# Reordering the work around the ends of the head pairs in a fused attention and mixture-of-experts kernel on eight cores

## The chip, the cores and the metric

One Trainium2 chip, all 8 cores, each with the same program on its own 256 query rows; no core talks to another. The metric is the device time in microseconds of the slowest core. The kernel before takes 289.05 us, the median of 3 runs (288.38 to 289.66).

## What is computed

One layer over 2048 tokens of width 128. The normalised rows go through attention with 16 heads of 64, and, beside it, through a mixture of 8 experts (each token takes 2, up to a capacity); both are added to the input.

```python
q, k, v = split(xn @ w_qkv.T)                  # 16 heads of 64
q = q * cos + rotate_half(q) * sin + fenc      # the same for k
attn = softmax(q @ k.T / 8)
x = x + (attn @ v) @ w_out.T + b_out + moe(xn)
```

## The kernel before

Each core holds its 256 queries and goes over all 2048 keys. Heads are taken in 8 pairs (the two heads lie in the upper and lower 64 partitions), and a pair's 16 key blocks in 8 turns of two, so there are 64 turns, 0 to 63; pair p has turns 8p to 8p + 7. In turn t:

- **S** (the scores): TensorE adds four products per block into `scores_at`: high queries by high keys, low queries by high keys, high queries by low keys, and the negated row maximum (`mq`) through a constant matrix. There is one `scores_at`, so S of a turn waits for the exponential of the turn before. ScalarE then takes the exponential of 128x1024 into `probs`, and GpSimd adds it to `sums` (L332); in a few of the last turns VectorE does.
- **O** (the values): every second turn, for two turns, products of `probs` with `v` into `oT`.

In the same turns the next pair is made ready:

- `kk` p c: key chunk c (512 keys) of pair p. Three products into one of two `k_bank`s, then on VectorE (L871 to L877) its product with the sines (`k_sin`, which four transfers of the SyncE queue turn into `k_turn`), with the cosines, and the addition of `fenc`.
- `kf`: VectorE adds `k_turn` (L884), ScalarE casts the high part `kh` (L700). `kl`: VectorE takes the low part (L890), after which the bank is free for the chunk after next.
- `mx` p c i h: a product of 128 queries with 512 high keys into a bank of the `ring`, and VectorE's maximum over it (L904, two heads at a time).
- `me`: behind the last maxima, VectorE reduces them to `mneg` (L909), and ScalarE widens that to 128 columns (`mwide`, two copies, L719). `mq`: TensorE turns `mwide` by two products with the identity, ScalarE casts the result (L726). S of the next pair's first turn waits for that cast.
- `qp`, `qs`, `qh`, `ql`: the queries' product, their sum on GpSimd, high cast on ScalarE (L713), low part on GpSimd.
- `v` g s: value blocks, three products per block (L415), one cast on ScalarE (L732; in the last group two instructions per block, L734 and L735). `fe` c: a chunk of `fenc`, one product and one copy, in pair 0 alone.
- `ct`, `ex`: near the end, the experts' capacity count (four small products) and the experts' output (`ex` i j), with VectorE's work on them (L815 to L822, L928).

Every product goes through one helper, so all are L415; rows are told apart by tile names. The ring has three banks, filled in program order; a fill waits until the fill three places ahead of it has been read. The order of everything is one list: `make_plan` puts each event into a turn, in one of three parts (`rows`, `cols`, `full`), and a turn's events are issued in that order by all engines, each taking those that concern it, strictly one after the other:

```python
        plan[t] = rows.get(t, []) + cols.get(t, []) + full.get(t, [])
```

An engine therefore waits at the first event of its own that isn't ready, and all behind it waits too. What comes ahead of turn 0 is the fixed list `START`, which stays as it is.

Of the kernel before, what the change touches and what calls it, by code (L numbers as in the profile page):

```python
# [18 lines left out]
PAIRS = HEADS // 2  # L19
# [4 lines left out]
CHUNKS = N // CHUNK  # L24
# [13 lines left out]
TURNS = BLOCKS // TURN  # L38
ALL = PAIRS * TURNS
# [35 lines left out]
def mx_events(p, c, i):  # L75
    return [("mx", p, c, i, h) for h in range(2)]
# [20 lines left out]
LEFT_AT, FIRST_LEFT_AT = (-8, -6, -4, -2), (-7, -6, -4, -2)  # L97
# [5 lines left out]
MAX_TURNED_AT = -1  # L103
# [2 lines left out]
VALUES_AT = 1 - TURNS  # L106
DEN_AT, PROJ_AT = TURNS + 2, TURNS + 3
EXPERT_AT = {("gh",): 44, ("gl",): 44, ("lt",): 56, ("rank", 0): 56, ("rank", 1): 56,
             ("hd",): 57, ("rank", 2): 57, ("rank", 3): 57, ("ct",): 59, ("ex", 0, 0): 59, ("ex", 0, 1): 61, ("ex", 1, 0): 61, ("ex", 1, 1): 61}


def make_plan():

    rows, cols, full = {}, {}, {}

    def at(part, t, *ev):
        if ev not in START:
            part.setdefault(t, []).append(ev)

    for p in range(1, PAIRS):  # L120
        b = TURNS * p
        for c in range(CHUNKS):
            at(full, b + (WAVES_AT, FIRST_WAVES_AT)[p == 1][c], "kf", p, c)
            at(full, b + (LEFT_AT, FIRST_LEFT_AT)[p == 1][c], "kl", p, c)
    for t in range(ALL):
        at(rows, t, "S", t)
        at(cols, t + 2 - t % 2, "O", t)
    for p in range(PAIRS):
        b = TURNS * p
        last = p == PAIRS - 1  # L130
        at(cols, b + TURNS, "oc", p)
        if last:
            at(full, ALL - 1, "fold", p)
            at(cols, ALL, "dn")
            at(cols, ALL, "den", p)
        else:
            at(cols, b + TURNS, "fold", p)
            at(cols, b + DEN_AT, "den", p)
        at(full, b + WEIGHTS_AT, "wh", p)
        at(full, b + WEIGHTS_AT, "wl", p)  # L140
        if p >= 2:
            at(full, b + NEXT_WEIGHTS_AT - TURNS if p > 2 else 0, "wn", p)
        for s, c, i in FIRST_MAX_AT if p == 1 else MAX_AT:
            for ev in mx_events(p, c, i):
                at(rows, b + s, *ev)
        for h in range(2):
            at(rows, b + (TURNS + 2 if last else PROJ_AT), "pj", p, h)
    for c in range(CHUNKS):
        at(full, FENC_AT[c], "fe", c)
    for p in range(1, PAIRS):  # L150
        b = TURNS * p
        at(full, max(b + QUERY_AT, 0), "qp", p)
        at(full, max(b + QUERY_AT, 0), "qs", p)
        at(full, max(b + QUERY_HIGH_AT, 0), "qh", p)
        at(full, max(b + QUERY_LOW_AT, 0), "ql", p)
    for p in range(1, PAIRS):
        b = TURNS * p
        for c in range(CHUNKS):
            at(full, b + (KEYS_AT, FIRST_KEYS_AT)[p == 1][c], "kk", p, c)
    for p in range(1, PAIRS):  # L160
        at(cols, TURNS * p + MAX_TURNED_AT, "me", p)
        at(full, TURNS * p + MAX_TURNED_AT, "mq", p)
    for g in range(PAIRS // GROUP):
        for s in range(BLOCKS // V_BLOCKS[g]):
            at(full, GROUP * TURNS * g + VALUES_AT + s * V_BLOCKS[g] // 2 * 2 if g else FIRST_VALUES_AT[s], "v", g, s)
    for ev, t in EXPERT_AT.items():
        at(full, t, *ev)

    order = [("O", ALL - 2), ("dn",), ("O", ALL - 1), ("den", PAIRS - 1), ("oc", PAIRS - 1)]
    cols[ALL].sort(key=order.index)  # L170
    plan = {n - len(START): [ev] for n, ev in enumerate(START)}
    for t in sorted({*rows, *cols, *full}):
        assert t >= 0
        if t % TURNS == TURNS - 1 and t < ALL:

            rows[t].sort(key=lambda ev: ev[0] != "mx")

        rows.get(t, []).sort(key=lambda ev: ev[0] != "pj")
        plan[t] = rows.get(t, []) + cols.get(t, []) + full.get(t, [])
    return plan  # L180


PLAN = make_plan()
EVENTS = [ev for t in sorted(PLAN) for ev in PLAN[t]]
assert len(set(EVENTS)) == len(EVENTS)
# [884 lines left out]
```

## Time and profile before

| | |
|---|---|
| median of 3 runs | 289.05 us (288.38 to 289.66) |
| the profiled execution's own time | 286.64 us |
| its span on the slowest core (core 2) | 284.9 us |
| spans of the eight cores | 281.2 to 284.9 us |
| TensorE busy with products | 260.5 us, 91% of the span |
| VectorE busy | 223.0 us, 78% |
| GpSimd busy | 164.0 us, 58% |
| ScalarE busy | 134.7 us, 47% |

The span runs from a core's first to its last instruction; the time has 1.7 us more around it. Busy shares are means over stages that differ: the first 40 us load and normalise, turns 0 to 7 run to about 76 us, the pairs after that take some 29 us each, and the last 35 us have the experts in them.

### The profile page before, as it was taken

The numbers are of one execution on the slowest core, as the hardware profiler recorded it, in microseconds if no ns is written. First come the engines' busy times: TensorE is split into PE (matmuls) and PEld (weight loads), VectorE is DVE, ScalarE is ACT, GpSimd is POOL, SyncE is SP. The second block draws the span as 40 slices with busy tenths as digits, with TensorE's granted clock in tenths as the row PEclk, the third lists the DMA queues.
The fourth block names the chain that finished last, engine by engine and source line by source line (L and its number), as shares of the span: only waits on it lengthen the run. The fifth ranks groups of instructions, "written<-read, shape, count | busy, mean of one in ns | idle before, by whom it ended". The sixth has DMA issues, their size and how long they took to land.

```text
span 284.9 us, 6276 instructions; the slowest of 8 cores (281.2 to 284.9 us)
## 1 busy us (share of the span) xinstructions
PE 260.5 (91%) x2385; PEld 193.9 (68%) x2385; DVE 223.0 (78%) x446; ACT 134.7 (47%) x240; POOL 164.0 (58%) x103
## 2 busy tenths in 40 slices
PE   7599896989899999999999999999999998798994
PEld 7486375767677767776777677767776785575663
DVE  2786787598879888988898879888889787479971
ACT  2367464454444454445444554455356535551221
POOL 0222514358856984788478847884788566620800
PEclk9779998899999999999999999999999999999999
DMA  6996014311311131113111211130112115000000
GB/s 119 269 280 217 2 36 104 103 33 25 84 40 26 37 82 28 30 39 87 24 29 41 74 34 31 39 83 22 26 39 51 26 39 171 16 0 2 0 2 20
DMA packets 10429, 17.20 MB, mean 60 GB/s; under 512 B 2486, under 2 KB 4120, under 8 KB 10144
## 3 DMA queue, kind: packets, MB, share of 16 engines
q1 hardware_dynamic: 10400, 16.81, 23.2%
q8 instruction: 19, 0.31, 0.5%
q14 instruction: 10, 0.08, 0.1%
HBM read 9.33 MB, written 0.13 MB: 33 GB/s over the span
## 4 chain that ended last, share of the span: by engine, by line
PE 73%; DVE 12%; issue 7%; ACT 4%; DMA 2%; SPq 1%; DVEq 0%; ACTq 0%
PE ring L415 24%; PE scores_at L415 22%; PE oT L415 20%; PE k_bank L415 7%; DVE mparts L904 4%; DVE k_bank L884 2%; DMA probs<-in_x 1%; ACT mwide L719 1%; DVE acc L948 1%; DVE cos L797 1%; DMA k_turn<-k_sin 1%; DVE probs L781 1%; SPq L392 1%; ACT v L734 1%; DVE kl L890 1%
## 5 line engine op out<-in xcount | busy, mean ns | idle before, releaser
L332 POOL TENSOR_TENSOR sums<-sums,probs 128x1024 f32<-128x1024 f32 x45 | 107.2, 2383 | 51.7 <-ACT probs L640 39.1
L904 DVE TENSOR_REDUCE mparts<-ring 128x1 f32<-128x512 f32 x128 | 82.1, 683 | 31.6 <-PE ring L415 31.2
L640 ACT ACTIVATE probs<-scores_at 128x1024 f32<-128x1024 f32 x64 | 66.1, 1032 | 78.2 <-PE scores_at L415 78.2
L415 PE MATMUL oT<-probs,v 128*64 128x256 f32 x512 | 62.5, 385 | 0.0
L415 PEld LDWEIGHTS oT<-probs,v 128*64 128x64 f32 x512 | 33.8, 136 | 21.0 <-issue 6.6
L415 PE MATMUL scores_at<-qh,kh 64*128 64x256 f32 x256 | 42.0, 323 | 0.8 <-issue 0.5
L415 PE MATMUL scores_at<-qh,kl 64*128 64x256 f32 x256 | 36.3, 278 | 0.0
L415 PE MATMUL scores_at<-ql,kh 64*128 64x256 f32 x256 | 36.3, 278 | 0.0
L415 PE MATMUL scores_at<-mq,share 64*128 64x256 f32 x256 | 36.2, 277 | 0.0
L700 ACT CAST kh<-k_bank 128x512 fp32r<-128x512 f32 x32 | 18.8, 587 | 34.8 <-DVE k_bank L884 30.2
L415 PE MATMUL ring<-kh,qh 64*128 64x512 f32 x128 | 29.2, 449 | 4.8 <-ACT logits L735 1.7
L415 PEld LDWEIGHTS scores_at<-qh,kh 64*128 64x128 f32 x256 | 24.3, 184 | 13.0 <-issue 9.3
L332 POOL TENSOR_TENSOR sums<-probs 128x1024 f32<-128x1024 f32 x7 | 16.7, 2387 | 19.1 <-ACT probs L640 19.1
L415 PEld LDWEIGHTS scores_at<-ql,kh 64*128 64x128 f32 x256 | 24.4, 186 | 0.3
L415 PEld LDWEIGHTS scores_at<-mq,share 64*128 64x128 f32 x256 | 24.5, 186 | 0.0
L415 PEld LDWEIGHTS scores_at<-qh,kl 64*128 64x128 f32 x256 | 24.4, 185 | 0.0
L872 DVE TENSOR_TENSOR k_bank<-k_bank,cos 128x512 f32<-128x512 f32 x32 | 22.1, 690 | 1.5 <-PE k_bank L415 1.5
L884 DVE TENSOR_TENSOR k_bank<-k_bank,k_turn 128x512 f32<-128x512 f32 x28 | 19.4, 691 | 3.2 <-DMA k_turn<-k_sin 3.2
L415 PEld LDWEIGHTS ring<-kh,qh 64*128 64x128 f32 x128 | 12.4, 184 | 13.9 <-DVE mparts L904 6.7
L877 DVE TENSOR_TENSOR k_bank<-k_bank,fenc 128x512 f32<-128x512 f32 x28 | 19.6, 700 | 1.2
L415 PE MATMUL ring<-wvh,xh 128*128 128x256 f32 (+1 forms) x64 | 19.4, 303 | 0.2 <-DVE mparts L904 0.2
L890 DVE TENSOR_TENSOR kl<-k_bank,kh 128x512 fp32r<-128x512 f32 x28 | 19.1, 682 | 0.2
(129 smaller groups left out, 429.8 us busy)
## 6 DMA issues: line engine op xcount, KB each, us to landing
k_turn<-k_sin SPq DMA_DIRECT2D x112, 64.0 KB, 2.1
w_raw<-in_w SPq DMA_DIRECT2D x6, 192.0 KB, 2.6
probs<-in_x SPq DMA_DIRECT2D x4, 256.0 KB, 6.6
cos<-in_cos SPq DMA_DIRECT2D x4, 256.0 KB, 10.5
sin<-in_sin SPq DMA_DIRECT2D x4, 256.0 KB, 10.7
swapped<-in_swapped SPq DMA_DIRECT2D x1, 1024.0 KB, 13.1
swapped<-in_wd SPq DMA_DIRECT2D x1, 1024.0 KB, 5.6
probs<-in_four SPq DMA_DIRECT2D x4, 196.0 KB
```

The lines of the kernel that those rows point to most:

```text
L332: eng.tensor_tensor(to, to if n > 1 else old, new, ALU.add).then_inc(summed, 1)
L392: sp.dma_start(k_turns[n % 2][to:to + DH // 2, :], k_sins[n % 2][DH * h + 1 - half:DH * (h + 1):2, :])\
L415: return pe.matmul(o, l, r, start=start, stop=stop, skip_group_check=True)
L640: act.activation(probs[:, t % SLOTS, :, :, :].rearrange("p a b c -> p (a b c)"), scores_at[:, :, :].rearrange("p a b -> p (a b)"), ACT.Exp ...
L700: act.copy(kh[p % 2][:, CHUNK * c:CHUNK * (c + 1)], k_banks[n % 2][:, :]).then_inc(k_high_done, 1)
L719: ins = act.copy(mwide[:, i_q, :].rearrange("p (h r) -> p h r", h=2), mneg[:, :].rearrange("p (h i) -> p h i", i=OWN_BLOCKS)[:, :, i_q:i_q ...
L734: act.copy(v[g % 2][:, s, :], to[:, 0:GROUP * P])
L872: dve.tensor_tensor(k, k, cos[:, at], ALU.mult).then_inc(k_roped, 1)
L877: dve.tensor_tensor(k, k, fenc[:, at], ALU.add).then_inc(k_fenced, 1)
L884: dve.tensor_tensor(k, k, k_turns[n % 2][:, :], ALU.add).then_inc(k_summed, 1)
L890: dve.tensor_tensor(kl[p % 2][:, at], k_banks[n % 2][:, :], kh[p % 2][:, at].bitcast(F32), ALU.subtract).then_inc(k_rest_done, 1)
L904: dve.tensor_reduce(mparts[:, OWN_BLOCKS * h + i_q, c:c + 1], to[:, :], AX.X, ALU.max).then_inc(emptied["dve"], 1)
```

## The change

Only the order of events changes, no instruction is added or removed. It has these parts:

- **First pair** (turns 0 to 7): within the part `full`, `fe`, `v`, `qs` and `qh` stand ahead of the key events `kf`, `kl`, `kk`, `wh`, `qp`. In turn 3, the one with four pairs of maxima events, the first two stand ahead of S.
- **Pair ends** (turns 7, 15, ... 55): `kl` of the last key chunk moves from the turn before to behind the last maxima; `me` stands ahead of S; then come `v`, `mq`, and behind them `kf`, `ql`, `kk` of the pair after.
- **Experts**: `ct` and `ex` 0 0 move from turn 59 to turn 60.

```diff
-             ("hd",): 57, ("rank", 2): 57, ("rank", 3): 57, ("ct",): 59, ("ex", 0, 0): 59, ("ex", 0, 1): 61, ("ex", 1, 0): 61, ("ex", 1, 1): 61}
+             ("hd",): 57, ("rank", 2): 57, ("rank", 3): 57, ("ct",): 60, ("ex", 0, 0): 60, ("ex", 0, 1): 61, ("ex", 1, 0): 61, ("ex", 1, 1): 61}
...
-            at(full, b + (LEFT_AT, FIRST_LEFT_AT)[p == 1][c], "kl", p, c)
+            if c < CHUNKS - 1:
+                at(full, b + (LEFT_AT, FIRST_LEFT_AT)[p == 1][c], "kl", p, c)
+            else:
+                at(cols, b + MAX_TURNED_AT, "kl", p, c)
...
+    for p in range(1, PAIRS):
+        at(rows, TURNS * p + MAX_TURNED_AT, "me", p)
...
-    for p in range(1, PAIRS):
-        at(cols, TURNS * p + MAX_TURNED_AT, "me", p)
-        at(full, TURNS * p + MAX_TURNED_AT, "mq", p)
...
+        maxima = [ev for ev in rows.get(t, []) if ev[0] == "mx"]
+        early = maxima[:2] if len(maxima) > 2 else []
+        rows.get(t, []).sort(key=lambda ev: ev[0] != "pj" and ev not in early)
         if t % TURNS == TURNS - 1 and t < ALL:
 
-            rows[t].sort(key=lambda ev: ev[0] != "mx")
-
-        rows.get(t, []).sort(key=lambda ev: ev[0] != "pj")
+            order = ("mx", "me", "S")
+            rows[t].sort(key=lambda ev: order.index(ev[0]))
+            full[t].sort(key=lambda ev: ev[0] != "v")
+            at_v = sum(ev[0] == "v" for ev in full[t])
+            if t < ALL - 1:
+                full[t].insert(at_v, ("mq", t // TURNS + 1))
+        if t < TURNS:
+
+            full.get(t, []).sort(key=lambda ev: ev[0] not in ("fe", "v", "qs", "qh"))
```

TensorE in turn 1, behind the scores: two maxima products, the third `fenc` chunk, key chunk 2 of the next pair (`k_bank0`), and two fills of values (`wvh`, `wvl`: six products each). Before:

```order
L415 MATMUL ring1<-kh1,qh1 128x512
L415 MATMUL ring2<-kh1,qh1 128x512
L415 MATMUL ring0<-four,wf 128x512
L415 MATMUL k_bank0<-xh,wh1 128x512
L415 MATMUL k_bank0<-xl,wh1 128x512
L415 MATMUL k_bank0<-xh,wl1 128x512
L415 MATMUL ring1<-wvh,xh 128x256
```

The same place in the change:

```order
L428 MATMUL ring1<-kh1,qh1 128x512
L428 MATMUL ring2<-kh1,qh1 128x512
L428 MATMUL ring0<-four,wf 128x512
L428 MATMUL ring1<-wvh,xh 128x256
L428 MATMUL ring1<-wvl,xh 128x256
L428 MATMUL ring1<-wvh,xl 128x256
```

The twelve value products have moved ahead of the three key products.

ScalarE at the end of a pair (turns 13 to 16 here), before; the fourth row is the exponential of turn 15:

```order
L640 ACTIVATE probs<-scores_at 128x1024
L713 CAST qh<-q_sum 128x256
L640 ACTIVATE probs<-scores_at 128x1024
L719 COPY mwide<-mneg 128x128 x2
L700 CAST kh<-k_bank 128x512
L726 CAST mq<-ring 128x256
L732 COPY v<-ring 128x512
L640 ACTIVATE probs<-scores_at 128x1024
```

And in the change:

```order
L653 ACTIVATE probs<-scores_at 128x1024
L726 CAST qh<-q_sum 128x256
L732 COPY mwide<-mneg 128x128 x2
L653 ACTIVATE probs<-scores_at 128x1024
L745 COPY v<-ring 128x512
L739 CAST mq<-ring 128x256
L713 CAST kh<-k_bank 128x512
L653 ACTIVATE probs<-scores_at 128x1024
```

The widening has moved ahead of the exponential, the value cast ahead of the maxima's cast, and the next pair's key cast behind both (lines are 13 further down in the changed file, L732 there is L719 here).

TensorE around turn 59, before, from the projection of pair 6 on (the count is `ring<-mask,tri` and `ring<-ahead,ones`, the experts' output `ring<-swapped,hT`):

```order
L415 MATMUL ring<-wo,o_raw 128x128 x4
L415 MATMUL scores_at<-qh,kh 128x256 x2
...
L415 MATMUL scores_at<-mq,share 128x256 x2
L415 MATMUL ring<-mask,tri 128x8
L415 MATMUL ring<-ahead,ones 128x8
```

And in the change, up to the same count:

```order
L428 MATMUL scores_at<-mq,share 128x256 x2
L428 MATMUL oT<-probs,v 64x256 x8
L428 MATMUL ring<-mask,tri 128x8
L428 MATMUL ring<-ahead,ones 128x8
L428 MATMUL ring<-mask,tri 128x8
```

The scores of turn 60 and the values of turns 58 and 59 now stand ahead of the count. VectorE's own order is the same there.

## Rows read from the trace of the kernel before

**Rows 1.** The view of cores: span and mean granted TensorE clock.

```profile
core 2: 284.9 us, clock 0.980
core 3: 282.6 us, clock 0.988
```

**Rows 2.** The waits: total us, times, longest.

```profile
PE ring L415 <- ACT mwide L719: 5.8, 7, 1.6
```

**Rows 3.** Timeline, TensorE, turns 1 to 8: start, us, instruction, idle before.

```profile
48.15 0.62 PE L415 MATMUL k_bank<-xh,wh 128*128 128x512 f32 x1 [1.51 <-DVE kl L890]
51.99 0.39 PE L415 MATMUL scores_at<-qh,kh 64*128 64x256 f32 x2
57.90 0.50 PE L415 MATMUL ring<-kh,qh 64*128 64x512 f32 x2 [0.78 <-DVE mparts L904]
60.64 0.39 PE L415 MATMUL scores_at<-qh,kh 64*128 64x256 f32 x2
71.15 0.50 PE L415 MATMUL ring<-kh,qh 64*128 64x512 f32 x2
75.39 0.39 PE L415 MATMUL scores_at<-qh,kh 64*128 64x256 f32 x2 [0.51 <-issue]
```

**Rows 4.** Timeline, VectorE, turn 1.

```profile
47.41 0.68 DVE L890 TENSOR_TENSOR kl<-k_bank,kh 128x512 fp32r<-128x512 f32 x1
48.71 0.70 DVE L884 TENSOR_TENSOR k_bank<-k_bank,k_turn 128x512 f32<-128x512 f32 x1 [0.62 <-DMA k_turn<-k_sin]
```

**Rows 5.** Windows, 48 to 51 us, cores 2 and 4; PEclk third from the end.

```profile
48.00:51.00 3.00, 2.85 (x11) 2.56 (x12) 2.09 (x4) 1.14 (x3) 1.42 (x1) 0.56 0.76 168
48.00:51.00 3.00, 3.00 (x33) 2.78 (x31) 2.60 (x4) 2.06 (x4) 0.86 (x1) 1.00 0.81 249
```

**Rows 6.** Timeline, start to start: VectorE, ScalarE ahead of turn 0, and turn 7.

```profile
38.63 0.17 DVE L909 TENSOR_REDUCE mneg<-mparts 128x4 f32<-128x16 f32 x1
38.83 0.50 ACT L719 COPY mwide<-mneg 128x128 f32<-128x128 f32 x2 [1.07 <-DVE mneg L909]
74.92 0.37 ACT L726 CAST mq<-ring 128x256 fp32r<-128x256 f32 x1 [0.32 <-PE ring L415]
```

**Rows 7.** Timeline, all engines, the end of pair 1 (turns 15 and 16).

```profile
100.09 0.50 PE L415 MATMUL ring<-kh,qh 64*128 64x512 f32 x2
...
100.22 0.68 DVE L890 TENSOR_TENSOR kl<-k_bank,kh 128x512 fp32r<-128x512 f32 x1
...
100.81 1.28 DVE L904 TENSOR_REDUCE mparts<-ring 128x1 f32<-128x512 f32 x2
...
101.59 1.03 ACT L640 ACTIVATE probs<-scores_at 128x1024 f32<-128x1024 f32 x1 [1.75 <-PE scores_at L415]
...
102.52 0.48 ACT L719 COPY mwide<-mneg 128x128 f32<-128x128 f32 x2
...
103.14 0.68 PE L415 MATMUL ring<-ident,mwide 128*128 128x128 f32 x4 [0.69 <-ACT mwide L719]
...
103.86 0.37 ACT L726 CAST mq<-ring 128x256 fp32r<-128x256 f32 x1 [0.34 <-PE ring L415]
...
104.46 0.38 PE L415 MATMUL scores_at<-qh,kh 64*128 64x256 f32 x2
...
104.57 0.59 ACT L732 COPY v<-ring 128x512 f32<-128x512 f32 x1 [0.34 <-PE ring L415]
```

**Rows 8.** Timeline, ScalarE, the end of pair 6 (turn 55).

```profile
248.58 0.37 ACT L734 COPY v<-ring 128x256 f32<-128x256 f32 x1
```

**Rows 9.** Timeline, all engines, turns 59 and 60.

```profile
259.44 1.02 ACT L640 ACTIVATE probs<-scores_at 128x1024 f32<-128x1024 f32 x1 [2.86 <-PE scores_at L415]
...
260.65 0.39 PE L415 MATMUL ring<-mask,tri 128*128 128x8 f32 x2 [1.25 <-DVE inverse L936]
...
263.29 4.91 POOL L332 TENSOR_TENSOR sums<-sums,probs 128x1024 f32<-128x1024 f32 x2 [12.51 <-DVE sums L332]
...
265.94 2.29 DVE L822 SCALAR_TENSOR_TENSOR comb<-comb,stats 128x16 f32<-128x16 f32 x1
```

## The prediction

> **What bounds the kernel now.** I read the spans and clocks of the cores first. The slowest core starts its attention late and ends 284.9 us after its first instruction; core 3 needs 282.6 [rows 1]. So a gain counts only as far as the slowest of eight cores has it. Then the waits. TensorE is the engine that is nearly always busy in the pairs, so what matters is where it waits. One wait comes back at every pair end: the product that turns the maxima waits for the widened maxima, seven times, 5.8 us in all, the longest 1.6 us [rows 2]. Then the timeline of TensorE in the first pair, where the waits are larger [rows 3]: key chunk 2 waits 1.51 us for the low part of chunk 0 and starts at 48.15 us; the scores of turn 2 come at 51.99, 3.84 us later; the second two maxima of turn 3 wait 0.78 us; the scores of turn 4 start at 60.64, the last maxima at 71.15, the first scores of pair 1 at 75.39.
>
> **The first pair.** In turn 1 the wait is for VectorE's `kl`, 47.41 us and 0.68 us long [rows 4]. Nothing in the change makes that low part come earlier: the maxima that it stands behind are read as soon as VectorE is free. What changes is what TensorE does meanwhile. Before, three key products of 512 columns and twelve value products of 256 stand behind the wait and take the 3.84 us. The granted clock in 48 to 51 us was 0.56 on this core [rows 5], between the levels of 1.2 and 2.4 GHz. At the full one the same products take about 3.84 x 0.56 = 2.15 us, that is 0.12 us per 256 columns: 1.45 us for the values and 0.7 us for the keys. In the change the values (their two banks come free as the two maxima are read, about 46.8 and 47.5 us) run inside the wait, and the keys start at about 48.3 us. The scores of turn 2 then start at 48.3 + 0.75 = 49.1 us, 2.9 us earlier, if the clock stays up (for that see the rivals): 1.45 us is the values, the rest the clock and small starts.
>
> In turn 3 the wait of 0.78 us [rows 3] is for the first two maxima, which VectorE starts only after the scores. With those two ahead of the scores, VectorE reads them (2 x 0.64 us) while TensorE computes the scores (1.15 us), so the wait goes: -0.75 us. The key chunk of turn 3 comes 1.4 us later within its turn, behind the values; VectorE would take it after four maxima reads anyway, so it costs 0 to 0.5 us of VectorE's time and TensorE doesn't wait for it before turn 5. From the scores of turn 4 to the last maxima it takes 71.15 - 60.64 = 10.5 us [rows 3], in which VectorE has work without a pause from turn 5 on; the change leaves this as it is: 0. The transfers: chunk 1's `k_turn` lands just ahead of 48.71 us, VectorE waits 0.62 us for it [rows 4], and that stays. Chunk 2's then starts at 50.0 and, at the same 4 us, is there at 54, while VectorE comes to it at about 55. That is the next thing to be late, with 1 us to spare.
>
> Sum of the first pair up to the last maxima: -2.9 - 0.75 = -3.65 us.
>
> **Pair ends.** The chain is: maxima product, two reads, `mneg`, widening, turned product, cast, next scores. Two latencies [rows 6]: `mneg` to widening 0.20 us start to start where ScalarE is free; the cast's end to the scores 0.10 us (74.92 + 0.37 to 75.39). At the end of pair 1 [rows 7] the product starts at 100.09 and ends at 100.59, but the reads start at 100.81, behind `kl` (100.22, 0.68 us). With `kl` moved behind them they start at 100.59. They take 1.28 us, `mneg` follows 0.03 us later, the widening 0.20 us after that: 102.10 instead of 102.52, where it stood behind the exponential (101.59, 1.03 us). So the turned product comes at 102.72 instead of 103.14. But ScalarE now has, one after another, the widening (0.48), the exponential (1.03), the value cast (0.59) and only then the maxima's cast (0.37): 102.10 + 2.47 = 104.57, and with 0.10 the scores of turn 16 at 104.67. The rows overlap by 0.1 us each (101.59 + 1.03 is 102.62, the next starts at 102.52), which makes 104.37. Before: 104.46. So between -0.1 and +0.2 us; I take 0 for the four pair ends with one value cast (turns 15 to 39). The gain in the maxima's chain is eaten by the exponential and the value cast in front of the cast that TensorE waits for. ScalarE is idle 53% of the time, yet sets the time here.
>
> The end of the first pair (turn 7) has no value cast. From 71.15: reads 71.65, widening 73.16, exponential done 74.67, cast done 75.04, scores 75.14; with the overlaps 74.9. Before 75.39: -0.25 to -0.5, taken -0.35 us. The last two ends (turns 47 and 55) have two value blocks, each cast in two instructions, the larger 0.37 us [rows 8]: 0.74 us and two small ones against 0.59 above. Their maxima's cast is that much later; before, the value casts stood behind it and the scores did not wait for them. I take +0.2 us each, bounds 0 and +0.5. Together: -0.35 + 0 + 0.4 = +0.05 us.
>
> Covered costs: VectorE's `kl` behind the maxima, and `kk` on TensorE about 1.8 us later, so that VectorE begins that chunk 1.2 to 1.4 us later in its turn. It has an idle of over 1 us before the next pair's first maxima, so 0.1 to 0.3 us of lateness remains, which is gone before its next reads. Were VectorE without that pause, each end would cost 0.3 us. GpSimd's add comes 0.95 us later with the exponential; it is busy 58%, and its sum is wanted two turns on.
>
> **The experts.** Before, TensorE waits 1.25 us with the count at 260.65 [rows 9] for VectorE's `inverse`. In the change the scores of turn 60 stand there and wait for the exponential of turn 59 instead, which ends at 259.44 + 1.02 = 260.46 us [rows 9]: the same wait under another name. The count comes a turn's scores and two turns' values later, 3.0 us (1.15 + 1.9), at about 263.65, and its four products take 0.9 us: VectorE has it at 264.7. Before it could take it at about 263.2, when its last add was done (GpSimd's next add, which waits for that one, starts at 263.29), so it is 1.5 us late; but VectorE's chain there ends with an instruction of 2.29 us on 16 columns (265.94), which ends as GpSimd's two adds end (263.29 + 4.91 = 268.20) [rows 9]. By these rows VectorE is through at 268.2 either way, since both adds keep their times: 0, if its small steps still reach the pause between the adds at 265.7. On this the Trainium skill (GPSIMD Engine Reference, section 8, Key points) says that GpSimd shares its SBUF interfaces with VectorE and contends with VectorE instructions of two SBUF inputs or in a two-port mode; the 2.29 us agree with that. Without such contention the count's 1.5 us would be passed on, and the sum would be 1.5 us worse.
>
> **Sum.** -3.65 + 0.05 + 0 = -3.6 us: core 2's span 284.9 becomes 281.3, its time 286.64 becomes 283.0. A core that had no low clock there (core 4: 1.00 in 48 to 51 us [rows 5]) gains 1.5 us less, about 2.1; core 3 goes from 282.6 to 280.5 and stays behind core 2. The median of the runs shown is 2.4 us above the profiled time; I keep that: 289.05 - 3.6 = 285.4 us, 1.2% faster.
>
> **Rivals.**
> *The low clock stays* (0.17). Core 2 was at 0.56 behind the wait of 1.51 us; core 4, with the same program, stayed at 1.00 [rows 5]. The change leaves a shorter wait there, about 1.1 us with the products that start late counted, where there were 1.8. If the clock falls anyway, 1.5 us is not won: -2.1 us, 287.0 us. The Trainium skill (TensorE: Matmul & The Clock Gate, What's actually happening) says that the array's clock is halved after an idle stretch and rises after sustained work, at a point that depends on where the stretch falls, by which it would fall on some cores in some runs; that speaks for this case.
> *The count's lateness is passed on* (0.08), as worked out above: -2.1 us, 286.9 us. For it: by my count only 0.4 us lie between VectorE's request and the pause between the adds. Against it: the 2.29 us.
> *The gain is eaten at the pair ends, or the transfers pace the first pair* (0.14). If each of the seven ends costs half an exponential, 0.5 us, that is 3.5 us against 3.65: 289 us. If chunk 2's transfer, beside the other loads of that time, takes over 1 us more, turns 3 to 7 hang on it and only about 1 us is won: 288.0 us. Within 0.5% both.
> *Slower* (0.07). The exponential behind the widening holds `scores_at`, the next turn's scores, and both casts. If all of its 1.03 us shows at each of the seven ends, they cost 7.2 us: +3.6 us, 292.6 us. It decides from (3.65 + 1.45) / 7 = 0.73 us per end. Against it: the widening starts 0.42 us earlier, and the old wait of 0.8 us is there to be filled by values.
> *The forecast* (0.54): 285.4 us, its own range 284.3 to 286.6.
>
> **How the numbers follow.** This kernel's runs tell 0.5% (1.45 us) from no change. Faster by more: the forecast, the low clock and the count, 0.79; within: 0.14; slower: 0.07. The range must leave out no more than 0.2. Its low end is the forecast with the better bounds (-0.4 at the four ends, -0.4 at the last two, -0.15 at the first): 284.4, taken 284.2; its high end takes in the low clock, the count and the paced transfers: 288.1.
>
> **What would show it.** In the profile after: values products right behind the `fenc` product in turn 1, the wait for `kl` at about 1 us or none, scores of turn 2 some 7.5 us after those of turn 0 plus one exponential's wait, that is near 49 us on a core that starts turn 0 at 40.8; no wait for maxima reads in turn 3; the wait for the widening at pair ends down to about 0.5 us, with a new one of about 0.4 us ahead of the next scores, for the maxima's cast; from one pair's first scores to the next's still 28.6 to 29.6 us; the count waiting for nothing and `comb` still ending with GpSimd's adds. I am wrong if pair ends lose over 0.3 us each, if the low clock is there as before, or if the transfer of chunk 2 is waited for.

## The result

The changed kernel takes 285.55 us, the median of 4 runs (285.12 to 286.21); the kernel before, beside it, takes 289.36 us (4 runs, 288.38 to 290.73). The ratio is 0.990, with a 95% interval of 0.985 to 0.994: faster by 0.6 to 1.5%. (A ratio is formed from the undisturbed, fast runs of both kernels, a median from all runs, so that the two need not agree exactly.) A second series on another chip gives 286.55 against 288.6 us, ratio 0.991 (0.987 to 0.995). Forecast were 285.4 us and a range of 284.2 to 288.1.

The profiled execution takes 285.12 us. Spans and clocks of its cores, to be set beside [rows 1]:

```profile
core 0: 281.0 us, clock 0.987
core 1: 283.3 us, clock 0.982
core 2: 280.3 us, clock 0.996
core 3: 281.6 us, clock 0.988
core 4: 282.1 us, clock 0.994
core 5: 277.5 us, clock 0.996
```

Core 1, the slowest, starts its attention late: its first exponential stands at 44.81 us, where core 5 has it at 38.90. In 9 to 20 us, ahead of anything that the change touches, core 1's granted clock is 0.56 and core 5's is 1.00. In the profile before, the first exponentials of the eight cores lie between 38.83 and 42.67 us, and the slowest core's at 42.05. Spans are therefore a poor measure of this change. From the first exponential to the end the slowest core takes 242.9 us before (284.9 - 42.05) and 238.5 after (283.3 - 44.81); the mean over the eight cores is 242.1 before and 239.6 after. Everything below is read as the distance between ScalarE's exponentials, e0 to e63, one for each turn, which leaves the start out.

| us | before | after |
|---|---|---|
| e0 to e8, low clock in turn 1 (cores 0, 2, 5, 6, 7) | 34.5 to 34.6 (core 7 a little less) | |
| e0 to e8, without it (cores 1, 4) | 33.1 | |
| e0 to e8, the best (core 3) | 32.1 | |
| e0 to e8, cores 0, 1, 3, 5, 7 | | 30.5 to 30.6 |
| e0 to e8, cores 2, 6 | | 32.0, 31.9 |
| e0 to e8, core 4 | | 33.8 |
| pairs 1 to 6, e8 to e56, sum | 173.4 to 173.5 | 173.4 to 173.5 (core 3: 174.1) |
| e56 to e63 | 27.1 (core 1: 28.7) | 27.1 (core 3: 28.0) |

On the two cores in brackets the granted clock falls to 0.50 for a stretch, at 258.8 us (core 1, before) and at 244.4 us (core 3, after). So the whole gain lies in the first pair; there it is 2.6 us in the mean of the eight cores. The waits of core 1, one line each (total, times, longest), where before had 5.8 us in the first of them [rows 2]:

```profile
PE ring L428 <- ACT mwide L732: 3.3, 7, 1.3
...
DVE k_bank L897 <- DMA k_turn<-k_sin: 2.7, 2, 1.9
...
PE scores_at L428 <- ACT probs L653: 1.5, 2, 1.2
...
PE scores_at L428 <- ACT mq L739: 1.1, 1, 1.1
```

The wait for the widened maxima has gone down by 2.5 us over seven ends, and yet pairs 1 to 6 are as long as before. The last two lines are waits for ScalarE, ahead of scores. The longer one behind "ACT probs" replaces the count's [rows 9]. The one behind "ACT mq" was not there before; it is a single wait, at the end of pair 6 (turn 55).

**The first pair**, core 1, to be set beside [rows 3, 4]: start, length, engine, instruction, idle before.

```profile
48.77 1.28 DVE L917 TENSOR_REDUCE mparts<-ring 128x1 f32<-128x512 f32 x2
...
49.51 0.38 PE L428 MATMUL ring<-wvh,xh 128*128 128x256 f32 x1 [0.72 <-DVE mparts L917]
...
49.97 0.68 DVE L903 TENSOR_TENSOR kl<-k_bank,kh 128x512 fp32r<-128x512 f32 x1
...
51.03 0.40 PE L428 MATMUL k_bank<-xh,wh 128*128 128x512 f32 x1
...
51.41 0.70 DVE L897 TENSOR_TENSOR k_bank<-k_bank,k_turn 128x512 f32<-128x512 f32 x1 [0.76 <-DMA k_turn<-k_sin]
51.82 0.39 PE L428 MATMUL scores_at<-qh,kh 64*128 64x256 f32 x2
...
55.51 0.50 PE L428 MATMUL ring<-kh,qh 64*128 64x512 f32 x2
56.04 2.57 DVE L917 TENSOR_REDUCE mparts<-ring 128x1 f32<-128x512 f32 x4 [0.15 <-PE ring L428]
56.80 0.49 PE L428 MATMUL ring<-kh,qh 64*128 64x512 f32 x2
```

The values start while VectorE is still at the maxima and fill the wait for `kl`; the key products follow `kl` (49.97 + 0.68) at 51.03 without a wait, and one key product of 512 columns takes 0.40 us where it took 0.62 at the lower clock [rows 3]. In turn 3 the second two maxima (56.80) follow the first two (55.51) with no wait, where 0.78 us stood [rows 3].

**A pair end**, core 1, end of pair 1, beside [rows 7]:

```profile
98.77 0.50 PE L428 MATMUL ring<-kh,qh 64*128 64x512 f32 x2
...
99.30 1.29 DVE L917 TENSOR_REDUCE mparts<-ring 128x1 f32<-128x512 f32 x2 [0.33 <-PE ring L428]
...
100.83 0.49 ACT L732 COPY mwide<-mneg 128x128 f32<-128x128 f32 x2 [2.31 <-DVE mneg L922]
...
101.23 1.02 ACT L653 ACTIVATE probs<-scores_at 128x1024 f32<-128x1024 f32 x1
...
101.47 0.68 PE L428 MATMUL ring<-ident,mwide 128*128 128x128 f32 x4 [0.34 <-ACT mwide L732]
...
102.15 0.58 ACT L745 COPY v<-ring 128x512 f32<-128x512 f32 x1
...
102.61 0.38 ACT L739 CAST mq<-ring 128x256 fp32r<-128x256 f32 x1
...
103.09 0.39 PE L428 MATMUL scores_at<-qh,kh 64*128 64x256 f32 x2 [0.24 <-issue]
```

Counted from the last maxima product (98.77, and 100.09 before), the widening comes after 2.06 us (2.43 before), the turned product after 2.70 (3.05), the maxima's cast after 3.84 (3.77), the next scores after 4.32 (4.37). What VectorE and TensorE give, 0.35 us, ScalarE takes back with the exponential and the value cast that now stand between the widening and the cast.

**The last turns**, core 1, beside [rows 9]:

```profile
259.32 0.39 PE L428 MATMUL scores_at<-qh,kh 64*128 64x256 f32 x2 [1.21 <-ACT probs L653]
...
262.01 4.85 POOL L345 TENSOR_TENSOR sums<-sums,probs 128x1024 f32<-128x1024 f32 x2 [11.69 <-DVE sums L345]
262.34 0.39 PE L428 MATMUL ring<-mask,tri 128*128 128x8 f32 x2
...
263.44 0.17 DVE L828 SCALAR_TENSOR_TENSOR comb<-ring,mask 128x16 f32<-128x16 f32 x1 [1.58 <-PE ring L428]
263.65 0.73 DVE L831 TENSOR_TENSOR comb<-comb,gates 128x16 f32<-128x16 f32 x1
...
264.62 2.26 DVE L833 TENSOR_SCALAR stats<-stats 128x2 f32<-128x2 f32 x1
```

The scores wait 1.21 us where the count waited 1.25, the count waits for nothing, and VectorE waits 1.58 us for it. Its small steps then run into GpSimd's two adds: the one of 263.65 takes 0.73 us and ends about when the first add does, one more gets through, and the one of 264.62 ends at 266.88 with the second add (262.01 + 4.85 = 266.86). In the kernel before the same two-column step stood in front of the pause between the adds and ended with the first of them:

```profile
263.68 2.03 DVE L820 TENSOR_SCALAR stats<-stats 128x2 f32<-128x2 f32 x1
```

### The profile page after: what moved, and what is told of

Its sections match the earlier page's. It is cut to its first block, busy times and chain, and to the rows that moved or that the text cites. A ratio compares the mean times of both kernels' runs of the same rounds, so it can differ in the third digit from the quotient of the medians.

```text
span 283.3 us, 6276 instructions; the slowest of 8 cores (277.5 to 283.3 us)
## 1 busy us (share of the span) xinstructions
PE 261.4 (92%) x2385; PEld 194.3 (69%) x2385; DVE 222.5 (79%) x446; ACT 133.6 (47%) x240; POOL 163.7 (58%) x103
## 4 chain that ended last, share of the span: by engine, by line
PE 74%; DVE 12%; issue 6%; ACT 4%; DMA 3%; SPq 1%; DVEq 0%; ACTq 0%
PE ring L428 23%; PE oT L428 21%; PE scores_at L428 21%; PE k_bank L428 9%; DVE mparts L917 5%; DMA probs<-in_x 2%; DVE k_bank L897 1%; DVE acc L961 1%; ACT probs L653 1%; ACT mwide L732 1%; DVE probs L794 1%; DMA k_turn<-k_sin 1%; ACT v L747 1%; SPq L405 1%; DVE mneg L922 0%
## 5 line engine op out<-in xcount | busy, mean ns | idle before, releaser
L428 PEld LDWEIGHTS oT<-probs,v 128*64 128x64 f32 x512 | 33.8, 136 | 21.0 <-issue 6.6
L884 DVE TENSOR_TENSOR k_sin<-k_bank,swapped 128x512 f32<-128x512 f32 x28 | 19.1, 683 | 6.0 <-PE k_bank L428 6.0
```

The source lines that it names most:

```text
L428: return pe.matmul(o, l, r, start=start, stop=stop, skip_group_check=True)
L884: dve.tensor_tensor(k_sins[n % 2][:, :], k, swapped[:, at], ALU.mult).then_inc(k_sined, 1)
```

## The experiments

The first four ran on a chip where cores 4 to 7 had a mean clock of about 0.95 under every kernel, the one before too (294.94 us there); these times say nothing of an order of events: the pair ends alone and the count alone come out 1.6 us under the kernel before, and the first pair alone 1.8, though only this one is faster on cores 0 to 3. So the traces of this chip are read on cores 0 to 3. The others ran on a second chip, beside 24 runs of the kernel before (288.6 us).

### The first pair alone

```diff
+        maxima = [ev for ev in rows.get(t, []) if ev[0] == "mx"]
+        early = maxima[:2] if len(maxima) > 2 else []
+        rows.get(t, []).sort(key=lambda ev: ev[0] != "pj" and ev not in early)
+        if t < TURNS:
+            full.get(t, []).sort(key=lambda ev: ev[0] not in ("fe", "v", "qs", "qh"))
```

> The kernel before with the first-pair part of the change alone (values ahead of keys in turns 0 to 7, the two early maxima of turn 3); pair ends and count as before. Theory: nearly the whole gain is here. From the first exponential of pair 0 to that of pair 1 30.8 us (before 34.6 with the low clock, 33.1 without; the change 30.5), pair 1 to 7 as before (29.07, 28.6, ...), time 3.3 to 3.8 us under before, ratio 0.987 to 0.989. Rival (the gain is the shorter wait for the widened maxima at the seven pair ends, 5.8 to 3.3 us): about a third of the gain, 1.3 us, ratio 0.9955.

Measured: 293.1 us. e0 to e8 is 30.7 to 30.8 us on cores 0, 1 and 3, as in the changed kernel but for 0.2; core 2 has 33.0, and that is the late transfer told of below. Two exponentials and a wait of core 3:

```profile
38.88 1.03 ACT L645 ACTIVATE probs<-scores_at 128x1024 f32<-128x1024 f32 x1 [0.56 <-PE scores_at L420]
...
47.17 1.02 ACT L645 ACTIVATE probs<-scores_at 128x1024 f32<-128x1024 f32 x1 [0.37 <-PE scores_at L420]
```

```profile
PE ring L420 <- ACT mwide L724: 5.8, 7, 1.6
```

e0 to e2 is 8.29 us, against 9.65 before without the low clock and 11.16 with it. The wait at the pair ends is that of before [rows 2], and the pairs are as long as before. So this part makes the gain. The trace of cores 0 to 3 shows it, and not the time: 293.1 against 294.94 us is 0.994, where 0.987 to 0.989 was expected.

### The pair ends alone

```diff
-    early = maxima[:2] if len(maxima) > 2 else []
...
-            full.get(t, []).sort(key=lambda ev: ev[0] not in ("fe", "v", "qs", "qh"))
...
-             ... ("ct",): 60, ("ex", 0, 0): 60, ...
+             ... ("ct",): 59, ("ex", 0, 0): 59, ...
```

(Against the changed kernel.)

> The kernel before with the pair-end part alone (last low part behind the last maxima, widening ahead of the exponential, values, turned maxima, next keys). Theory: the wait for the widened maxima falls from 5.8 to 3.3 us, but the first scores of the next pair stand 4.0, 4.32 (four times), 4.52, 4.52 us behind the last maxima product, where they stood 4.24, 4.37 (four), 4.38, 4.38: the sum of the seven is 0.15 us less, the time the same within 0.3 us. Rival (the wait that is gone is gained): 2.5 us less, ratio 0.991.

Measured: 293.32 us. The waits of core 3:

```profile
PE ring L423 <- ACT mwide L727: 3.3, 7, 1.3
...
PE scores_at L423 <- ACT mq L734: 1.1, 1, 1.1
```

The same 3.3 and 1.1 us as in the changed kernel. The next scores stand 4.03 us behind the last maxima product at turn 7 (4.24 before), 4.33 us at four ends (4.36), 4.52 at turns 47 and 55 (4.39 and 4.38). Added up: -0.21 - 0.13 + 0.27 = -0.07 us. 2.5 us less waiting are worth next to nothing.

### The count alone

```diff
-             ... ("ct",): 59, ("ex", 0, 0): 59, ...
+             ... ("ct",): 60, ("ex", 0, 0): 60, ...
```

> The kernel before with the count and the first experts' output moved from turn 59 to 60 alone. Theory: the count's last step ends with GpSimd's two adds either way, and TensorE waits 1.2 to 1.4 us for the exponential instead of VectorE: from the exponential of turn 56 to that of turn 63 27.1 us as before, time the same within 0.2 us. Rival (the count's 1.5 us is passed on): 28.6 us there, 1.5 us more.

Measured: 293.36 us; e56 to e63 is 27.09 us on all four cores, 27.13 before (without core 1 and its low clock there). Core 3:

```profile
PE scores_at L415 <- ACT probs L640: 1.5, 2, 1.2
...
PE ring L415 <- ACT mwide L719: 5.8, 7, 1.6
```

The wait has only changed its name, at no cost. The rival by which the count's lateness is passed on falls.

### The maxima's cast ahead of the value cast

If the value cast is what eats the pair ends' gain, moving it behind must give the gain back. The edit is one of ScalarE's order alone: in its list each `mq` moves ahead of the value events directly in front of it, and ScalarE's count of ring reads follows that list. Against the changed kernel:

```diff
+def maxima_first(events):
+    ...
+        if ev[0] == "mq" and ev[1]:
+            while out[n - 1][0] == "v":
+                n -= 1
+        out.insert(n, ev)
...
+ACT_EVENTS = maxima_first(EVENTS)
...
-            for ev in EVENTS:
+            for ev in ACT_EVENTS:
```

> The whole change, and on ScalarE alone the maxima's cast ahead of the value casts at the pair ends; TensorE's order stays that of the change. Theory (what the widening won at pair ends is eaten by the value casts in front of the cast that the scores wait for): maxima's cast at 3.42 us behind the last maxima product at all seven ends instead of 3.84 and 4.01, the next pair's first scores at about 4.0 instead of 4.32 (four ends), at 4.0 instead of 4.52 (turn 47) and at 3.9 instead of 4.52 (turn 55): 2.4 us less than the change, about 6 us less than before, ratio 0.979 to 0.981. Rival (TensorE's own products, or the exponential, set the pair end, and the cast's place is nothing): as the change, ratio 0.988 to 0.990.

> The kernel with the maxima's cast ahead of the value casts on ScalarE once more, beside the change itself. Theory: 2.2 to 2.4 us under the change, ratio to before 0.979 to 0.982. Rival (what pair ends give back is lost to other waits, or the slowest core is set by its start alone): within 0.7 us of the change.

Measured: 288.12 us on the first chip (294.94 for the kernel before), and on the second 284.2 us (7 runs), ratio to before 0.985 (0.980 to 0.990), the best of all versions. The end of pair 1 on core 5 (second chip):

```profile
93.99 0.50 PE L445 MATMUL ring<-kh,qh 64*128 64x512 f32 x2
...
96.05 0.50 ACT L749 COPY mwide<-mneg 128x128 f32<-128x128 f32 x2 [2.30 <-DVE mneg L939]
96.45 1.01 ACT L670 ACTIVATE probs<-scores_at 128x1024 f32<-128x1024 f32 x1
96.69 0.68 PE L445 MATMUL ring<-ident,mwide 128*128 128x128 f32 x4 [0.34 <-ACT mwide L749]
97.41 0.37 ACT L756 CAST mq<-ring 128x256 fp32r<-128x256 f32 x1
97.68 0.59 ACT L762 COPY v<-ring 128x512 f32<-128x512 f32 x1
98.00 0.39 PE L445 MATMUL scores_at<-qh,kh 64*128 64x256 f32 x2
```

The widening and the turned product are where they are in the changed kernel (2.06, 2.70 us), the cast comes after 3.42 us in place of 3.84, the scores after 4.01 in place of 4.32 or 4.52, and at the last end after 3.89. Over the six ends from turn 15 on that is the 2.4 us that was expected. Pairs 1 to 6 take 28.7, 28.3 to 28.5, 28.3, 28.3, 29.3 and 28.7 to 28.8 us, in sum 171.6 to 171.9, which is only 1.6 to 1.9 us less than in the changed kernel: the first turn of pairs 2 to 6 is 0.07 to 0.26 us longer each, some 0.7 us together; what holds it there stays open. At 4.01 us the cast no longer sets the scores. TensorE's own third key product starts at 97.68, 3.69 us behind the maxima product, and the scores follow it without a pause; at the last end, where no key products stand, they follow the cast.

That the value cast ate the gain at the pair ends is thereby shown; the share of the exponential in front of it was not measured. The times agree (284.2 against 286.55 us), though the intervals of the two ratios meet, and the ratio to before was expected at 0.979 to 0.982.

### The changed kernel once more

> The whole change once more, for the comparison with the runs of this call. Theory: ratio 0.987 to 0.990 to before; in the first pair 30.5 us from its first exponential to that of pair 1 on most cores, and 1.0 to 1.5 us more on those where the first of the next pair's transfers (key chunk 1) lands late.

Measured: 286.55 us, ratio 0.991 (0.987 to 0.995), 12 runs, where 0.987 to 0.990 was expected. It is what the other kernels of this chip are held against. Its chunk-1 transfer was late on cores 0 and 2, and these are the two slowest cores of its profile (286.0 and 284.9 us).

### Without the early maxima of turn 3

```diff
-        early = maxima[:2] if len(maxima) > 2 else []
+        early = []
```

> The change without its early maxima: in turn 3 all four maxima products stand behind the scores, the rest as changed. Theory: TensorE waits 0.7 to 0.8 us for VectorE's reads between the two pairs of maxima again, and from the exponential of turn 2 to that of turn 4 it is 8.5 to 8.7 us instead of 7.9; time 0.7 us over the change. Rival (with the values ahead of the keys VectorE has time, the early maxima are worth nothing): 7.9 to 8.0 us.

Measured: 286.63 us, ratio 0.995 (0.991 to 0.998). The 0.7 us over the change that was expected can't be read from these times: the medians are 0.08 us apart, and the intervals of the ratios overlap. Turn 3 on core 1:

```profile
50.75 0.39 PE L428 MATMUL ring<-kh,qh 64*128 64x512 f32 x2
51.18 2.57 DVE L917 TENSOR_REDUCE mparts<-ring 128x1 f32<-128x512 f32 x4 [1.10 <-PE ring L428]
51.92 0.50 PE L428 MATMUL ring<-kh,qh 64*128 64x512 f32 x2 [0.78 <-DVE mparts L917]
```

The wait of 0.78 us is back, and VectorE waits 1.10 us ahead of the first maxima. e2 to e4 is 8.80 to 8.83 us on the ordinary cores and 7.88 with the early maxima: they are worth 0.93 us there. On cores 0 and 4, which have the late transfer, it is 8.16, as it is with them on such cores (8.15 to 8.18): there VectorE is behind anyway, and they are worth nothing. (Core 6 has the late transfer and a low clock behind it: 9.67, where such cores have 9.41 to 9.44 with them.)

### The loads later: is it they that make the transfer late?

In the changed kernel three loads (the output weights, their bias, the input rows for the sum) are issued in turn 1, beside the late transfer. Here they are issued in turn 6.

```diff
-                elif ev == ("S", 1):
+                elif ev == ("S", 6):
```

> The change with three loads (output weights, own rows, bias; 704 KB) issued in turn 6 instead of turn 1, where they stand right behind the transfer of key chunk 1. Theory (these loads make chunk 1's k_turn land late on some cores): no core over 8.5 us between the exponentials of turns 0 and 2 except with a low clock; VectorE's wait for the transfer 0.8 us on all. Rival (the lateness has another source, as the other cores' traffic): some cores still at 9.3 to 10 us.

Measured: 285.66 us, ratio 0.991 (0.988 to 0.995), the time of the changed kernel. Core 2:

```profile
DVE k_bank L897 <- DMA k_turn<-k_sin: 4.3, 2, 2.3
```

and core 3:

```profile
DVE k_bank L897 <- DMA k_turn<-k_sin: 2.7, 2, 2.0
```

The transfer is as late as before on cores 2, 4 and 6 (e0 to e2 9.42, 9.13, 9.42 us) and ordinary on the odd ones. The loads are not the cause, and the theory falls. What else may be (other cores' traffic, for one) was not tested. In their new place they are not free: on cores 0 and 1 pair 1 takes 29.7 and 29.6 us in place of 29.0, and VectorE waits 0.56 and 0.45 us for a later `k_turn` between the exponentials of turns 9 and 10.

## Why the prediction was right, and which steps were not

**The first pair** was forecast at -3.65 us for a core with the low clock, -0.35 more at the end of turn 7: -4.0. Measured -4.0 (34.55 to 30.5) where the transfer is in time and the core had the low clock before. The steps: scores of turn 2 at 8.3 us behind those of turn 0 (49.1 - 40.8), measured 8.28 to 8.32; the early maxima -0.75, measured -0.93, as VectorE's own 1.10 us wait goes too. The gain without the low clock was forecast 1.5 us less; cores 1 and 4 of before have 33.1, which is 1.5 below. Core 3 of before, the one named in the sum, had 32.1 and so gains 1.6 us and not 2.1.

**What is late next** was missed. The step said that chunk 1's wait "stays" and that chunk 2's transfer is the next to be late, with 1 us to spare. It is chunk 1's; chunk 2's addition comes 6.4 to 7.0 us after its `k_sin` on the changed kernel's cores, without a wait. From the start of chunk 1's `k_sin` to VectorE's addition it takes 4.6 to 4.7 us on all 24 traced cores of kernels with the old order of turn 1 (before, pair ends alone, count alone). With the new order it takes 4.6 to 4.9 on 38 of 56 cores, and 6.1 to 7.3 us on the other 18, always even-numbered: core 2 with the first pair alone, cores 2, 4 and 6 of the changed kernel, cores 0 and 2 in its repetition. VectorE on core 2 of the changed kernel, with the exponentials of turns 0 and 2:

```profile
40.11 1.03 ACT L653 ACTIVATE probs<-scores_at 128x1024 f32<-128x1024 f32 x1 [0.56 <-PE scores_at L428]
...
48.33 0.70 DVE L897 TENSOR_TENSOR k_bank<-k_bank,k_turn 128x512 f32<-128x512 f32 x1 [2.31 <-DMA k_turn<-k_sin]
...
49.54 1.03 ACT L653 ACTIVATE probs<-scores_at 128x1024 f32<-128x1024 f32 x1
```

VectorE waits 2.31 us and not 0.76. ScalarE's `kh` cast of that chunk stands in front of the exponential of turn 2, so e0 to e2 is 9.43 us and not 8.3, and e0 to e8 32.0 and not 30.5. Such a core keeps 1.4 us less of the gain. It did not set the time here, though only by 0.1 us: the slowest core (1, 283.3 us) had an ordinary transfer and a late start, and the next (6, 283.2 us) a late transfer. In the repetition it did: core 0, the slowest, has the late transfer, a low clock behind it and 33.5 us from e0 to e8. Moving the work on chunk 1 behind the scores of turn 2 should take the exponential out of it; that wasn't tried.

**The low clock** was a rival with 0.17. It is gone from turn 1 on all eight cores, but core 4 has it in turn 3. The windows of core 4 (length; busy us of TensorE, weight loads, VectorE, ScalarE, GpSimd; granted clock; DMA share; GB/s):

```profile
51.00:54.00 3.00, 1.09 (x11) 0.87 (x12) 2.90 (x6) 0.87 (x2) 2.36 (x1) 0.94 0.39 87
54.00:57.00 3.00, 3.00 (x21) 2.56 (x18) 2.33 (x5) 1.03 (x1) 0.73 (x1) 0.50 0.00 0
```

TensorE is busy 1.09 of 3 us behind its late transfer, and then runs at 0.50, the lower of its levels (1.2 of 2.4 GHz). e0 to e8 is 33.8 us, 1.9 more than on cores 2 and 6: it is slower than the same core before (33.1). The rival was real on one core of eight, for a reason that it did not name. The rule that was weighed for it (the Trainium skill, TensorE: Matmul & The Clock Gate, What's actually happening) agrees with these rows: an idle stretch, then the halved clock, on some cores only. In all the traces 11 of 24 cores have the low clock in turn 1 with the old order and none of 56 with the new; four of the 56 have it in turn 3, and all four have the late transfer.

**Pair ends.** "0 for the four ends", bounds -0.1 and +0.2: measured -0.04 each. The last two +0.2 each: measured +0.13 and +0.14. Turn 7 -0.35: measured -0.22, a smaller gain than its bounds of 0.25 to 0.5 allowed, because the scores start at 4.01 us, 0.22 us behind the end of the cast (3.42 + 0.37) and not 0.10. The chain left TensorE's own key products out: on core 1 the third starts 3.68 us behind the maxima product (73.73 - 70.05), and the scores follow it without a pause. The sum, forecast +0.05, is -0.1. The prediction named the cause rightly (the exponential and the value cast in front of the maxima's cast), and the fourth experiment shows the value cast's share by taking it away. The new wait of 0.4 us ahead of the scores was forecast for every end; there is none at turn 7, and it is 0.24 us at four ends, 0.44 at turn 47 and 1.14 at turn 55. The rivals that priced an end at 0.5 or 1 us fall, and slower with them.

**The count.** 0 was right, and so was the wait under another name. One step was not: that VectorE's small steps "still reach the pause between the adds". Only one of them gets into the pause; the two-column instruction of 2.26 us comes behind it, and VectorE is through 0.4 us behind the adds, not with them; it costs nothing, as e56 to e63 keeps its 27.1 us.

**The median.** 289.05 - 3.6 = 285.4 us, measured 285.55. The sum was made for core 2, and the slowest core is now core 1, with a start 2.8 us later (44.81 and 42.05) and a stretch behind it that is 4.4 us shorter. The profiled executions differ by only 1.5 us (286.64 and 285.12). And not all cores gain alike. By the prediction's two prices (3.6 us for the five cores with the low clock, 2.1 for the three without) the mean gain would be 3.0 us; from the first exponential to the end it is 2.5, as the late transfer, with the low clock behind it on core 4, costs cores 2, 4 and 6 together some 6 us. The second series, 286.55 against 288.6 us and 0.991, lies further from the forecast of 0.988 than the first. That the medians meet the forecast so closely is partly luck.

## What to carry to other kernels

A wait that is shortened on the waiting engine is worth only what comes through the engine between: here TensorE's wait fell by 2.5 us and nothing was won, until the cast that the next scores wait for stood ahead of the value casts, which they don't wait for; follow the chain to the next instruction of the bound engine, with everything that now stands in front of each step. A wait is best filled with work that was behind it (values inside the wait for `kl`), and once that is done, ask of every transfer nearby what it holds when it is late, on each core. And where cores start at different times, measure a change from a mark behind the start to a mark ahead of the end, on all cores, before believing the spans.

## What was not expected of the hardware

The small transfers (`k_sin` to `k_turn`, four for each chunk) take 2.1 us to land in the median. That some take longer is common: in every kernel, the one before too, about one in six takes over 2.5 us, the longest 3.9, and hardly anything waits for those. Chunk 1's are different. With the old order of turn 1 all 96 traced land within 2.2 us. With the new order the fourth of the four takes 3.5 to 4.7 us on 18 of 56 cores, none of them odd-numbered, and the other three never do; on core 2 of the kernel with later loads it is 3.6 us. This one VectorE waits for. The loads are excluded; the cause stays open.

The instruction of two columns at 264.62 us is held for 2.26 us, until GpSimd's two adds end; in the kernel before it took 2.03 us, until the first of them ended, and the one with 16 columns 2.29 us, until the second did [rows 9]. The Trainium skill (GPSIMD Engine Reference, section 8, Key points) says that VectorE and GpSimd contend on shared SBUF interfaces when VectorE's instruction has two SBUF inputs or a two-port mode; the trace shows the hold. Of the two conditions the two-column instruction can't meet the first, as it reads one tile and a constant; whether it runs in a two-port mode no run here shows.
